# Two units of each batch turned by squares in a two-layer attention block, and the values weighed in another order

### What does this kernel compute?

```python
def cross_attention(x, ctx, Wq, Wk, Wv, Wo, bo):
    B, N, _ = x.shape
    M = ctx.shape[1]
    q = (x @ Wq).reshape(B, N, H, DH).transpose(0, 2, 1, 3)
    k = (ctx @ Wk).reshape(B, M, H, DH).transpose(0, 2, 1, 3)
    v = (ctx @ Wv).reshape(B, M, H, DH).transpose(0, 2, 1, 3)
    sim = jnp.einsum('bhid,bhjd->bhij', q, k) * SCALE
    attn = jax.nn.softmax(sim, axis=-1)
    out = jnp.einsum('bhij,bhjd->bhid', attn, v)
    out = out.transpose(0, 2, 1, 3).reshape(B, N, I)
    return out @ Wo + bo
x = cross_attention(layer_norm(x, ln1_g, ln1_b), layer_norm(x, ln1_g, ln1_b), Wq1, Wk1, Wv1, Wo1, bo1) + x
x = cross_attention(layer_norm(x, ln2_g, ln2_b), context, Wq2, Wk2, Wv2, Wo2, bo2) + x
hg = layer_norm(x, ln3_g, ln3_b) @ Wff1 + bff1
h, gate = (hg[..., :FF], hg[..., FF:])
ff = h * jax.nn.gelu(gate, approximate=False) @ Wff2 + bff2
```

### What does the change do?

A second unit of each batch is turned by squares. Each of the two has its own squares in SBUF, its own scratch and its own counts of what was stored and fetched; the first is fetched behind the store of the second. TensorE turns two units in place of three. The weighing takes heads 8 to 15 first, which TensorE has turned, and heads 0 to 7 behind them, which are all fetched. It stands right behind the scores of its step, ahead of every item, and the projection stands behind the items. The bank of the projection's result, which the first of the two halves leaves, is the later half's, and so are the uses of that bank in the feed-forward part and for the fill-in matmuls. ScalarE and VectorE swap the halves that they copy. The items of "w" and "v" are placed a little otherwise.

```diff
--- before.py
+++ after.py
@@ -16,8 +16,9 @@
 UPB = HEADS // HG
-BY_SQUARES = 1
+BY_SQUARES = 2
 BY_PE = UPB - BY_SQUARES
+HALVES = (1, 0)
 LAYERS = 2
@@ -46,8 +47,8 @@
 FF_RESIDUAL_AT = {CLOSING: (0, 1), CLOSING + 1: (2, 3), CLOSING + 3: (4, 5), CLOSING + 5: (6, 7)}
-CROSS_W_AT = ([-7] + 4 * [-6] + [-4] + 3 * [-3] + 3 * [-2] + 2 * [-1] + 2 * [1],
-              [2, 3, 4, 4, 5, 5, 6, 7, 8, 8, 9, 9, 10, 11, 12, 13])
+CROSS_W_AT = (2 * [-7] + 4 * [-6] + 2 * [-4] + 3 * [-3] + 3 * [-2] + 2 * [1],
+              [2, 2, 4, 5, 5, 6, 6, 8, 9, 9, 10, 10, 12, 13, 14, 17])
 PERIOD = max(FF_Y_AT)
@@ -116,7 +117,7 @@
                 a = 0
-                for s, count in enumerate((0, 0, 3, 1, 0, 1, 2, 1)):
+                for s, count in enumerate((0, 0, 3, 1, 1, 1, 1, 1)):
                     for _ in range(count):
@@ -138,8 +139,8 @@
                     for half in range(2):
-                        late = 1 if n else half if b % 2 else 0
-                        self.put(base + n * UNITS + b * UPB + 1 + late, ("v", L, n, b, half))
+                        late = 2 * half if n else half + b % 2
+                        self.put(base + n * UNITS + b * UPB + late, ("v", L, n, b, half))
@@ -148,7 +149,9 @@
             now = [it for it in its if it not in late]
-            count = 0 if S % PERIOD == CLOSING and S > 0 else 1
+            T = S % PERIOD
+            weighing = T % UPB == UPB - 1 and UPB < T < LAYER_UNITS
+            count = 0 if T == CLOSING and S > 0 or weighing else 1
             self.first[S], self.rest[S], self.late[S] = now[:count], now[count:], late
@@ -283,8 +286,8 @@
         pt = sb("pt", [P, BY_PE, HG * P])
-        sq = sb("sq", [P, SQUARES, BY_SQUARES * HG, SQUARE])
-        pt_sq = sb("pt_sq", [P, SQUARES, BY_SQUARES * HG, SQUARE])
+        sq = sb("sq", [P, BY_SQUARES, SQUARES, HG * SQUARE])
+        pt_sq = sb("pt_sq", [P, BY_SQUARES, SQUARES, HG * SQUARE])
         ot = sb("ot", [P, 2, CHUNKS // 2, P])
@@ -309,7 +312,7 @@
         ot_ps = [bank(f"ot_ps{i}") for i in range(2)]
-        y_ps = ot_ps[0]
+        y_ps = ot_ps[1]
         it_ps += [*sc_ps, y_ps]
@@ -328,7 +331,8 @@
         scores, nmax_s, exps, recips, probs_normed = sem("scores"), sem("nmax_s"), sem("exps"), sem("recips"), sem("probs_normed")
-        turned, pt_s, squares_turned, stored, moved = sem("turned"), sem("pt_s"), sem("squares_turned"), sem("stored"), sem("moved")
+        turned, pt_s, squares_turned = sem("turned"), sem("pt_s"), sem("squares_turned")
+        stored, moved = ([sem(f"{what}{i}") for i in range(BY_SQUARES)] for what in ("stored", "moved"))
@@ -362,6 +366,10 @@
+        def squares_no(k):
+
+            return k // UPB * BY_SQUARES + k % UPB
+
         def moved_by(ab):
@@ -388,11 +396,10 @@
-            engine.wait_ge(pv, 2 * ab + HALF_NO[half] + 1)
+            engine.wait_ge(pv, 2 * ab + HALVES.index(half) + 1)
             if ab:
-                engine.wait_ge(y_half, 2 * (ab - 1) + half + 1)
+                engine.wait_ge(y_half, 2 * (ab - 1) + HALVES.index(half) + 1)
             copy(ot[:, half, :, :], ot_ps[half][:].rearrange("p (c n) -> p c n", n=P)).then_inc(ot_s[half], 1)
-        HALF_NO = (0, 1)
@@ -425,21 +432,24 @@
             load_wo(0, 1)
-            def move_squares(L, n, b):
-
-                ab = att_batch(L, n, b)
-                sp.wait_ge(squares_turned, (ab + 1) * BY_SQUARES)
+            def store_squares(L, n, b, q, k):
+
                 squares = PHASES[n].squares
-                if ab:
-                    sp.wait_ge(moved, moved_by(ab - 1))
-                sp.dma_start(turns[:, 0:squares], sq[:, 0:squares].rearrange("p j h c -> p j (h c)")).then_inc(stored, 16)
-                sp.wait_ge(stored, 16 * (ab + 1))
-                if ab:
-                    sp.wait_ge(pv, 2 * ab)
+                sp.wait_ge(squares_turned, squares_no(k) + 1)
+                if k >= UPB:
+                    sp.wait_ge(moved[q], moved_by(k // UPB - 1))
+                sp.dma_start(turns[q, :, 0:squares], sq[:, q, 0:squares]).then_inc(stored[q], 16)
+
+            def fetch_squares(L, n, b, q, k):
+
+                squares, j_rows = PHASES[n].squares, PHASES[n].J
+                sp.wait_ge(stored[q], 16 * (k // UPB + 1))
+                if k >= UPB:
+                    sp.wait_ge(pv, 2 * att_batch(L, n, b))
                 for j in range(squares):
-                    rows = min(SQUARE, (PHASES[n].J - j * SQUARE + 15) // 16 * 16)
-                    sp.dma_start(pt_sq[j * SQUARE:j * SQUARE + rows].rearrange("c i h x -> c i (h x)"),
-                                 turns[:, j].rearrange("(i c) x -> c i x", i=SQUARES)[0:rows]).then_inc(moved, 16)
+                    rows = min(SQUARE, (j_rows - j * SQUARE + 15) // 16 * 16)
+                    sp.dma_start(pt_sq[j * SQUARE:j * SQUARE + rows, q],
+                                 turns[q, :, j].rearrange("(i c) x -> c i x", i=SQUARES)[0:rows]).then_inc(moved[q], 16)
@@ -470,8 +480,13 @@
                 unit = unit_at(S - T_LAG)
-                if unit and unit[3] == BY_SQUARES - 1:
-                    move_squares(*unit[:3])
+                if unit and unit[3] < BY_SQUARES:
+                    L, n, b, q, k = unit
+                    store_squares(*unit)
+                    if q:
+                        fetch_squares(L, n, b, q - 1, k - 1)
+                    if q == BY_SQUARES - 1:
+                        fetch_squares(*unit)
             STORES = (FG, B - 2, B)
@@ -707,17 +722,18 @@
                 pe.wait_ge(item_out, done("v", L, n, b, 1))
-                for half in range(2):
+                for half in HALVES:
                     if half == 0:
-                        pe.wait_ge(moved, moved_by(ab))
+                        for u in range(BY_SQUARES):
+                            pe.wait_ge(moved[u], moved_by(ab))
                     for h in range(half * HEADS // 2, (half + 1) * HEADS // 2):
                         u, t, col = h // HG, h % HG, h % (HEADS // 2) // 2 * P
-                        turned_h = pt_sq[0:J, :, h, :] if u < BY_SQUARES else pt[0:J, u - BY_SQUARES, t * P:(t + 1) * P]
+                        turned_h = pt_sq[0:J, u, :, t * SQUARE:(t + 1) * SQUARE] if u < BY_SQUARES else pt[0:J, u - BY_SQUARES, t * P:(t + 1) * P]
                         ins = nc.tensor.matmul(ot_ps[half][DH * (h % 2):DH * (h % 2) + DH, col:col + P],
                                                v_sb[0:J, ab % VRING, h * DH:(h + 1) * DH], turned_h, start=True, stop=True)
                     ins.then_inc(pv, 1)
-            def project(L, n, b, q, k, halves=range(2)):
+            def project(L, n, b, q, k, halves=HALVES):
                 ab = att_batch(L, n, b)
@@ -725,7 +741,8 @@
                         c = half * CHUNKS // 2 + ch
-                        ins = nc.tensor.matmul(y_ps[:, 0:P], ot[:, half, ch, :], wo_sb[:, n, c, :], start=(c == 0), stop=(c == CHUNKS - 1))
+                        ins = nc.tensor.matmul(y_ps[:, 0:P], ot[:, half, ch, :], wo_sb[:, n, c, :],
+                                               start=(half, ch) == (HALVES[0], 0), stop=(half, ch) == (HALVES[1], CHUNKS // 2 - 1))
                     ins.then_inc(y_half, 1)
@@ -767,10 +784,12 @@
                 if unit and unit[3] == UPB - 1 and not closing:
-                    project(*unit, range(1 if in_two_steps(*unit[1:3]) else 2))
+                    weighed = unit
+                else:
+                    weighed = None
                 halved = unit_at(S - Y_LAG - 1)
                 if halved and halved[3] == UPB - 1 and in_two_steps(*halved[1:3]):
-                    project(*halved, (1,))
+                    project(*halved, HALVES[1:])
                 if closing:
@@ -779,6 +798,8 @@
                     item(it)
+                if weighed:
+                    project(*weighed, HALVES[:1 if in_two_steps(*weighed[1:3]) else 2])
                 if B - 1 not in ff_rows:
@@ -861,7 +882,7 @@
                 if unit and unit[3] == UPB - 1:
-                    copy_weighed(act, nc.scalar.copy, att_batch(*unit[:3]), 0)
+                    copy_weighed(act, nc.scalar.copy, att_batch(*unit[:3]), HALVES[1])
                 for it in late:
@@ -948,11 +969,11 @@
-                ab, squares = att_batch(L, n, b), PHASES[n].squares
+                squares = PHASES[n].squares
                 dve.wait_ge(probs_normed, k + 1)
-                if q == 0 and ab:
-                    dve.wait_ge(stored, 16 * ab)
-                nc.vector.transpose(sq[:, 0:squares, HG * q:HG * (q + 1), :].rearrange("p j t c -> p t j c"),
+                if k >= UPB:
+                    dve.wait_ge(stored[q], 16 * (k // UPB))
+                nc.vector.transpose(sq[:, q, 0:squares].rearrange("p j (t c) -> p t j c", c=SQUARE),
                                     probs[:, k % PRING, :, 0:squares * SQUARE].rearrange("p t (j c) -> p t j c", c=SQUARE)
@@ -1004,7 +1025,7 @@
                 if unit and unit[3] == UPB - 1:
```

(12 more changed lines are left out.)

### Where does the old version spend its time?

How to read it: one execution, slowest core, us unless ns; L and a number is a source line. 1 busy time by engine, 2 the same in 40 slices (tenths; PEclk the granted TensorE clock), 3 DMA queues, 4 the chain that set the end, 5 groups by cost and what they waited for, 6 DMA issues and landing times.

```text
span 432.8 us, 10613 instructions; the slowest of 8 cores (431.4 to 432.8 us)
## 1 busy us (share of the span) xinstructions
PE 420.8 (97%) x3574; PEld 377.8 (87%) x3574; DVE 313.7 (72%) x780; ACT 333.0 (77%) x1343; POOL 171.1 (40%) x220
## 2 busy tenths in 40 slices
PE   7989999999999999999999999999999999999997
PEld 7878888888997998888988889898899898898897
DVE  2978777797767866865779876869776777676554
ACT  2787887888887888886367978788898788889722
POOL 2546553424232754531222546434433332635220
PEclk9999999999999999999999999999999999999999
DMA  7932011110410134110022111110131111111101
GB/s 194 243 116 63 32 27 48 50 52 29 142 46 17 41 95 144 39 53 17 0 86 87 48 51 51 48 48 28 27 97 51 35 35 37 35 52 50 35 3 48
DMA packets 24374, 25.98 MB, mean 60 GB/s; under 512 B 3648, under 2 KB 19520, under 8 KB 24320
## 3 DMA queue, kind: packets, MB, share of 16 engines
q1 hardware_dynamic: 24320, 25.30, 19.7%
HBM read 17.42 MB, written 7.86 MB: 58 GB/s over the span
## 4 chain that ended last, share of the span: by engine, by line
PE 86%; DVE 5%; DMA 3%; ACT 3%; issue 1%; SPq 1%; POOL 1%; DVEq 0%
PE ot_ps L716 14%; PE ot_ps L728 13%; PE it_ps L560 9%; PE tr_ps L695 9%; PE it_ps L562 8%; PE it_ps L561 8%; PE sc_ps L560 7%; PE sc_ps L561 6%; PE sc_ps L562 6%; PE tr_ps L743 2%; DMA x<-in_x 2%; PE ot_ps L743 2%; PE it_ps L618 1%; ACT probs L835 1%; PE it_ps L580 1%
## 5 line engine op out<-in xcount | busy, mean ns | idle before, releaser
L547 POOL TENSOR_TENSOR probs<-probs,rrec 128x308 f32<-128x308 f32 (+1 forms) x128 | 111.5, 871 | 193.6 <-DVE rrec L1001 193.3
L835 ACT ACTIVATE probs<-sc_ps,nmax 128x128 f32<-128x128 f32 (+1 forms) x512 | 170.8, 355 | 2.5 <-DVE nmax L977 2.1
L835 ACT ACTIVATION_READ_ACCUMULATOR probs<-sc_ps,nmax 128x1 f32 x512 | 109.4, 214 | 0.0
L886 DVE TENSOR_TENSOR w_lo<-it_ps,w_hi 128x312 fp32r<-128x312 f32 (+1 forms) x128 | 73.7, 583 | 34.0 <-ACT w_hi L809 32.6
L809 ACT CAST w_hi<-it_ps 128x312 fp32r<-128x312 f32 (+1 forms) x128 | 64.8, 510 | 29.4 <-PE it_ps L562 26.4
L977 DVE TENSOR_REDUCE nmax<-sc_ps 128x4 f32<-128x308 f32 (+1 forms) x128 | 73.3, 573 | 10.2 <-PE sc_ps L562 9.5
L846 ACT COPY pt<-tr_ps 128x512 f32<-128x512 f32 (+1 forms) x96 | 56.9, 593 | 18.3 <-PE tr_ps L695 17.3
L728 PE MATMUL ot_ps<-wo_sb,ot 128*128 128x128 f32 x512 | 64.7, 275 | 0.0
L728 PEld LDWEIGHTS ot_ps<-wo_sb,ot 128*128 128x128 f32 x512 | 60.8, 192 | 0.0
L695 PE MATMUL tr_ps<-ident,probs 128*128 128x128 f32 (+1 forms) x384 | 57.7, 272 | 0.0
L560 PE MATMUL sc_ps<-w_hi,xt_hi 128*128 128x312 f32 (+1 forms) x128 | 51.5, 402 | 2.3 <-ACT probs L835 2.3
(11 more groups left out here) (100 smaller groups left out, 772.7 us busy)
## 6 DMA issues: line engine op xcount, KB each, us to landing
pt_sq<-turns SPq DMA_DIRECT2D x96, 64.0 KB, 2.0
turns<-sq SPq DMA_DIRECT2D x16, 256.0 KB, 2.0
turns<-sq SPq DMA_DIRECT2D x16, 192.0 KB, 1.9
raw<-in_wqk SPq DMA_DIRECT2D x4, 512.0 KB, 5.8
wo_sb<-in_wo SPq DMA_DIRECT2D x4, 512.0 KB, 8.0
raw<-in_wqk SPq DMA_DIRECT2D x4, 448.0 KB, 8.8
hid<-in_wv SPq DMA_DIRECT2D x2, 512.0 KB, 6.8
raw<-in_w SPq DMA_DIRECT2D x2, 512.0 KB, 4.6
```

What stands on the lines that cost most here:

```text
L547: nc.gpsimd.tensor_tensor(pr, pr, rrec[:, k % PRING, :].unsqueeze(2).to_broadcast([P, HG, J]), ALU.mult).then_inc(probs_normed, 1)
L835: ins = nc.scalar.activation(probs[:, k % PRING, t, 0:ph.J], sc_ps[k % 2][:, t * ph.JP:t * ph.JP + ph.J], ACT.Exp, bias=nmax[:, k % PRING, ...
L886: nc.vector.tensor_tensor(w_lo[:, w_slot(g), cols], src[:, 0:ph.HI * ph.GJ], w_hi[:, w_slot(g), cols].bitcast(F32), ALU.subtract).then_inc ...
```

### How fast was the old version?

| | |
|---|---|
| three timed runs | 434.26, 436.98, 492.27 us; median 436.98 |
| the profiled execution | 434.61 us, span of its slowest core 432.8 us |
| PE (TensorE) busy | 420.8 us, 97% of the span, 3574 matmuls |
| DVE (VectorE) busy | 313.7 us, 72% |
| ACT (ScalarE) busy | 333.0 us, 77% |
| POOL (GpSimd) busy | 171.1 us, 40% |
| the chain that ended last | PE 86%, DVE 5%, DMA 3%, ACT 3% |
| granted TensorE clock | full in every slice |
| PE waits, the longest of one kind | 2.3 us in all, for the exponentials |

### What was predicted before the run?

The prediction took TensorE to bound the kernel: 14.1 us of transposes saved less 3.2 us of waiting for the second unit's squares gives 10.9 us, from 434.6 us in the profiled execution to 424 us, range 418 to 433.

### Did it help?

New time over old: 1.062, so slower.

The changed kernel took 462.72 us (median of four runs, 460.76 to 465.67), the kernel before 436.64 us (median of four). The ratio is 1.062, with a 95% interval of 1.054 to 1.071: slower. One of the four runs of the kernel before, at 492.27 us, was in a slow state and is left out of the ratio. The profiled execution took 465.67 us; its slowest core, core 2, spans 463.9 us, against 432.8 us before.

A forecast was written before the change was run, and what follows sets the result against it.

The forecast's parts named there:

- TensorE bounds the kernel: Self-attention stretch: TensorE busy 84.0 of 85.0 us, so what leaves it leaves the time unless something new makes it wait.
- four transposes cost 0.44 us, 14.1 in all: One unit's four TensorE transposes leave each of 32 batches, at 0.44 us a batch, saving 14.1 us.
- the new order only reorders TensorE's work: Weighing the later half first and putting the projection behind the items only reorders TensorE's work; no cost was added.
- VectorE stays under its limit: Self-attention stretch: VectorE gains 8 x 0.68 = 5.4 us of square transposes, reaching 72 of about 81.5 us.
- a term that the forecast named and put at nothing: The fuller VectorE queue may add a little; no size was given in the sum.
- eight more turns in such a window: VectorE's added square transposes in the 85 us self-attention stretch, eight of up to 0.68 us, 5.4 us.
- The slack is about nothing there: Second unit's last fetch lands about 72.2, its half is weighed from 72.1; 0.1 us wait per batch, 3.2 us total.
- The way was estimated at 5.4 us from the turn: Second unit, turned by about 66.8: store 2.0 us, four fetches 1.7, last landing about 2 behind its issue, about 72.2.
- the sum's own batch: Self-attention batch weighed at 61.84; next weighing put 10.6 us later, less 0.8 of items and 0.44 saved, at 71.2.
- The strongest way to the other side: Second fetch over 1 us late every batch, VectorE late too; TensorE waits 26 us against 14 saved: 447 us; slower 0.07.

### Why was the prediction wrong?

The forecast was 424 us, 3% faster; measured were 462.7 us, 6% slower, beyond the top of the range at 433.

**The main cause.** TensorE waits for the second unit's squares. From its turn through store and fetches to the last landing, the second unit's way takes 6.2 us in self-attention and 5.2 in cross-attention at the median, and up to 8.5. The weighing asks for the squares sooner in 16 of 32 batches on the slowest core: 22.6 us of waiting against 0.5 before. Behind several of the waits the engine's granted clock stood at half, which cost that core about 11.4 us more. Of 83 batches of all cores in which the weighing began over 5.4 us behind the turn, 1 waited; of 95 in which it began within 4.2 us, 72 did. This was read from the traces, from the differences between batches and between cores; no run took the wait away.

**The account of the slowest core.** It spans 31.1 us more. TensorE's idle time went from 12.0 us (432.8 - 420.8) to 41.3 us (463.9 - 422.6), up by 29.3: 22.1 from the wait for squares, and 7.2 from its other listed waits, which rose from 8.4 to 15.6 us. These are for VectorE above all, 10.4 us in place of 3.7, and half of that rise is a wait of the moved projection for the copy of the weighed half. Its busy time rose by 1.8 us, the sum of 11.4 lost to the clock and about 9.6 saved.

**TensorE bounds the kernel, and four transposes cost 0.44 us, 14.1 in all: right for the transposes, not for the sum.** Counted from one start to the next at full clock and without the listed waits, the transposes take 38.4 us before and 24.5 after, 13.9 less. The matmuls of the items take about 3 us less as well. But the scores take 3 us more and the weighing 3 to 4, so that only about 9.6 us of busy time went. The forecast took it that the new order only reorders TensorE's work, at no cost; it cost these 6 to 7 us, and most of the 7.2 us of other waits come at the moved places or behind VectorE. What of this the order did, and what the fuller VectorE, was not separated.

**VectorE stays under its limit: right by its busy time.** It has 70.1 us of work in a window of 90 us in self-attention, and its busy time rose by 12.5 us to 70% of the span. But an engine under its limit can still be late: TensorE waits for it 6.7 us more than before, a term that the forecast named and put at nothing. (The forecast counted eight more turns in such a window, which holds six to seven batches.)

**"The slack is about nothing there", priced at 0.1 us a batch: the step that failed.** The reasoning was that the second fetch lands at about the moment at which the later half has been weighed, and that so little waiting follows. Measured, the wait is 22.6 us on the slowest core, 0.7 us a batch, and 16.8 us in the mean of the eight. Three things were wrong in it.

- The way was estimated at 5.4 us from the turn: 2.0 us for the store, the last of four fetches issued some 1.4 us behind the first, and 2 us until it lands. Measured in self-attention it took 5.7 to 8.5 us on the eight cores, 6.2 at the median. The store (2.1 us) and the issues (1.4 us) were as estimated; the first fetch is issued 0.3 us late, as the first unit's four stand ahead of it, and the last lands in 2.3 us. In the 16 late batches of the slowest core the last landing took 3.0 us at the median and up to 4.2. The Trainium skill, page "DMA: Bandwidth & Descriptors", section "Latency and other measured facts", says that the latency of HBM is higher under load. This fits with the mean traffic, which rose from 60 to 86 GB/s, and with a store of squares that took 2.2 to 4.2 us behind a weight load and 1.9 to 2.1 at the same place without one; the rest of the spread is not explained.
- One batch of self-attention was reckoned for all 32, and with a length of 10.6 us, from eight batches in 85 us. The next weighing in the trace before came 12.8 us later, so the sum's own batch had 2.2 us more room than it says, and in the changed kernel the batch of that place waited on no core. Other places have less: 4.1 to 5.3 us from the turn to the first half of the weighing in four of eight batches of self-attention, against 6.4 and more in the rest, and 2.8 to 5.5 in most of cross-attention, where a batch took 8.35 us. Half of the waiting, 11.6 of 22.6 us, is there.
- A slack of nothing was priced as if lateness came on average. A fetch that lands early gives nothing back, and one that lands late stops the engine. Waits of 0.2 to 2.2 us in half of the batches came of it.

**The strongest way to the other side was the right mechanism, at a chance of 0.07.** It said that the second fetch would land over 1 us late in every batch, with 0.8 us of waiting each, 26 us in all, for 447 us. The waiting was near this size, though it fell on half of the batches. The profiled execution, at 465.7 us, took 19 us more than that: about 11 for the clock, 7 for the other waits and 4.5 of saving that did not come, less 3.5 of waiting.

**The clock was left out.** It was full in every slice before, and the forecast took every removed or added microsecond at full speed. A stop of 2 us can now also cost what the work behind it loses: 4 us at a clock of 0.50 lose 2 us, as much as the wait itself. On the slowest core the 16 waits of 22.6 us came with 11.4 us of it.

**The slowest core was left out as well.** The spans of the eight cores spread over 15.4 us in place of 1.4. The median of the cores is 454.2 us, and the metric is the core at 463.9. In another execution core 2 was at 444.7 us with a clock of 0.992, and a different core was the slowest. So which core is slowest changes from one execution to the next. The least disturbed of all cores in four executions still took 443.5 us, at a clock of 0.992, so luck of this kind does not make the change a gain.

### What carries over to other kernels?

Work moved from a full engine to a round trip through memory is free only if its latest landing, not its median, is ahead of its reader: measure the room in every batch and not in one, from the start of one weighing to the next and from the latest of the units that go that way, and treat a slack of nothing as a wait. Look for other transfers that go to the queue just ahead of it. On an engine at 97% at full clock, price stops of about 2 us with what the clock may lose behind them, here half as much again as the waits on the slowest core. A new order of the same work is not free: ask of each moved piece whose result it now stands right behind. With eight cores and the slowest as the metric, a wait that differs by chance counts near its worst case.

### What did the runs show of the hardware?

- A stop of TensorE of 2.15 us was followed by at least 4 us at half clock (0.50, from 390 to 394 us, with 0.78 from 394 to 398), one of 1.94 us at 164.78 was not. Which stops do it changes from core to core and from execution to execution: the mean clock of core 2 was 0.974 in one and 0.992 in another.
- A fetch of 64 KB or less that usually lands in 2.0 to 2.3 us took 4.2 us in some cases, before (4.2 at most) as after. Before, nothing waited for it long.
- A store of 192 KB that went to the queue 2.8 us behind a load of 512 KB took 2.2 to 4.2 us on the eight cores, and 1.9 to 2.1 us at the same place in the next layer, where no such load is.
- Two of the eight self-attention batches of layer 0 had a long issue of a fetch on core 2, 2.27 and 1.75 us on the queue where 0.43 us is usual. The first:

```profile
99.31 0.38 SPq L451
99.73 2.27 SPq L451
102.03 0.43 SPq L451
102.51 2.42 DMA pt_sq<-turns
```

That batch waited 1.8 us, at 105.06. What holds the issue back is not shown.
